# Additions a whole batch behind, picks two batches ahead, and one ring unit less in a graph-attention kernel

### What does this kernel compute?

```python
xn = _layernorm(x)
h = (xn @ W).reshape(n, 8, 32)
a1 = sum(h * attn_l, -1); a2 = sum(h * attn_r, -1)
e = leaky_relu(a1[src] + a2[dst], 0.2)
ex = exp(e - segment_max(e, dst)[dst])
alpha = ex / segment_sum(ex, dst)[dst]
gnn = segment_sum(h[src] * alpha[:, :, None], dst) + bias
x = x + gnn + mix(xn)          # mix: normalized q, k; k2^T v; projection
x = x + ffn(_layernorm(x))     # top 2 of 8 experts, 256 -> 512 -> 256, layer norm
```

### What does the change do?

The additions of a batch's two steps are both done in the following batch (LAG goes from 1 to 2): the first behind the first scale, the second behind the exponents of the batch after. The step numbers and registers follow that, and the very last addition stands behind the loop. The one-hots have three buffers in place of two, paid for by one unit of the ring: RU goes from 5 to 4 (a unit is 1056 numbers per partition, a one-hot buffer 1024). `pick` is called two batches ahead, behind the first sum of a batch, and writes two PSUM banks in turn (2 and 4); the sums use two banks (0 and 3) in place of three. ScalarE makes the transposed one-hot of the batch after next before it makes the weights of the next.

```diff
-LAG = 1
+LAG = 2
-RU = 5
+RU = 4
-HQ = 2
-MB = [0, 3, 4]
+HQ = 3
+MB = [0, 3]
+PB = [2, 4]
...
+                if b + 2 < NB:
+                    transposed(b + 2, (q + 2) % R3, i + 1 if q < 1 else i + 2)
                 if not last:
                     weights(b + 1, (q + 1) % R3)
-                if b + 2 < NB:
-                    transposed(b + 2, (q + 2) % R3, i + 1 if q < 1 else i + 2)
...
                 pe.wait_ge(hotT_ready, b + 1)
-                wait(pe, u_ready, b)
+                wait(pe, u_ready, b - len(PB) + 1)
                 for j in range(TB):
-                    ins = mm(bank[2][:, j * PARTS * AW:(j + 1) * PARTS * AW], hotT[q][:, j, :],
+                    ins = mm(bank[PB[b % len(PB)]][:, j * PARTS * AW:(j + 1) * PARTS * AW], hotT[q][:, j, :],
...
             pick(0, 0)
+            pick(1, 1)
...
-                last = isinstance(i, int) and i == IT
-                if not last:
-                    pick(b + 1, (q + 1) % R3)
                 for s in steps_of(b):
...
                     ins.then_inc(summed, 1)
+                    if s == 0 and b + 2 < NB:
+                        pick(b + 2, (q + 2) % R3)
                     between(i, q, side, first, s)
...
-                pk = bank[2][:, 0:TB * PARTS * AW].rearrange("p (j k a) -> p j a k", k=PARTS, a=AW)
+                pk = bank[PB[b % len(PB)]][:, 0:TB * PARTS * AW].rearrange("p (j k a) -> p j a k", k=PARTS, a=AW)
...
                 if not begin:
-                    add(-1)
+                    add(-2)
...
+                if not begin:
+                    add(-1)
                 a, e = finished(b)
...
-                add(0)
...
             x2_var(2)
+            tile_last = dve.value_load(t_prog[0:1, (NB + 1) * PR:(NB + 1) * PR + 1], min_val=0, max_val=(NT - 1) * TW)
+            n = STEPS - 1
+            dve.wait_ge(summed, n + 1)
+            a = acc[:, bass.ds(tile_last, TW)]
+            v.tensor_tensor(a, bank[MB[n % len(MB)]][:, 0:TW], a, ALU.add).then_inc(added, 1)
             dve.wait_ge(added, STEPS)
```

More of the change, by code:

```diff
@@ L98 @@
 assert NB == IT * R3 + 1 and NT == FG * NG + 1 and (NT - 1) % R3 == 0 and B_LAST < IT
-assert MS == len(MB) and KS == 512
+assert KS == 512
 assert all(SB * (VAR_AT[g] - 2) - U + 1 == XG[g][1] for g in range(2)) and VAR_AT[1] == NB - 2
@@ L1382, in programs @@
                 for s in range(SB):
-                    v.tensor_scalar(prog[:, 2 - s:2 - s + NB, s], tile_of[:, :, 1 - s], -1.0, float(TW), ALU.add, ALU.mult)
+                    v.tensor_scalar(prog[:, 2:2 + NB, s], tile_of[:, :, s], -1.0, float(TW), ALU.add, ALU.mult)
                 row, over = turn_s[r, :], wrap[r, :]
@@ L1496, in _ @@
                     for s in range(SB):
-                        t = dve.value_load(t_prog[0:1, bass.ds(pair * PR + (PR + 1 if s == 0 else 2 * PR), 1)], min_val=0,
+                        t = dve.value_load(t_prog[0:1, bass.ds(pair * PR + 2 * PR + s, 1)], min_val=0,
                                            max_val=(NT - 1) * TW)
@@ L1547, in program @@
             def program(b):
-                lo, hi = max(0, 1 - b), LAG + 1 if b == NB - 1 else PR - 1
+                lo, hi = SB if b < 1 else 0, SB if b == NB - 1 else PR - 1
                 _, r = nc.values_load_multi_w_load_instructions(
```

### Where does the old version spend its time?

How to read it: one execution, slowest core, us unless ns; L and a number is a source line. 1 busy time by engine, 2 the same in 40 slices (tenths; PEclk the granted TensorE clock), 3 DMA queues, 4 the chain that set the end, 5 groups by cost and what they waited for, 6 DMA issues and landing times.

```text
span 2509.1 us, 32716 instructions
## 1 busy us (share of the span) xinstructions
PE 1958.9 (78%) x8711; PEld 1425.9 (57%) x8711; DVE 1651.2 (66%) x3559; ACT 957.1 (38%) x2085; POOL 1580.0 (63%) x1713
## 2 busy tenths in 40 slices
PE   8577768777777777777677778888887668899998
PEld 6455545555555555555554556666665444577776
DVE  7576766666766666666766767777777887433335
ACT  5433433333333333333333432323233556333332
POOL 5677777777777777777777777777777774000000
PEclk9788898898888888778887988888888878999999
DMA  8455555555555555555555555555655552100000
GB/s 250 132 149 148 149 145 149 146 148 149 147 147 148 148 147 148 144 147 150 148 145 150 144 158 167 163 168 163 170 161 151 138 138 79 41 19 14 17 19 27
DMA packets 164182, 330.66 MB, mean 132 GB/s; under 512 B 35700, under 2 KB 82394, under 8 KB 164014
## 3 DMA queue, kind: packets, MB, share of 16 engines
q0 software_dynamic: 78144, 220.11, 33.1%
q1 hardware_dynamic: 84418, 108.26, 14.4%
q10 hardware_dynamic: 1452, 0.38, 0.1%
HBM read 302.21 MB, written 26.39 MB: 131 GB/s over the span
## 4 chain that ended last, share of the span: by engine, by line
POOL 35%; issue 21%; PE 18%; DVE 8%; DMA 7%; POOLq 5%; ACT 2%; DVEq 2%; SPq 0%; ACTq 0%
POOL work L687 35%; DMA work<-h_tab,cols 7%; PE bank L1221 7%; PE bank L1211 5%; POOLq L680 5%; PE bank L1159 3%; DVE work L1629 2%; PE bank L964 2%; DVE zs L1569 1%; DVE acc L1637 1%; DVEq L1550 1%; DVE a2c L1571 1%; DVE a2c L1574 1%; DVE a2c L1573 1%; ACT work L784 0%
## 5 line engine op out<-in xcount | busy, mean ns | idle before, releaser
L687 POOL DMA_INDIRECT work<-h_tab,cols x1612 | 1528.5, 948 | 503.8 <-issue 469.5
L1159 PE MATMUL bank<-work 128*128 128x264 f32 x3608 | 1083.8, 456 | 10.3 <-DVE work L1629 10.3
L1159 PEld LDWEIGHTS bank<-work 128*128 128x128 f32 x3608 | 793.3, 227 | 193.7 <-issue 31.9
L1629 DVE TENSOR_TENSOR work<-work,bank 128x1024 f32<-128x1024 f32 x451 | 545.9, 1211 | 8.0 <-DVE X L1602 5.8
L790 ACT ACTIVATE bank<-a2c 128x64 f32<-128x64 f32 x226 | 51.5, 228 | 1188.2 <-DVE a2c L1576 1188.2
L1035 PE MATMUL bank<-a2p,work 128*128 x1808 | 94.9, 195 | 427.0 <-ACT work L784 414.8
L1569 DVE TENSOR_REDUCE zs<-bank 128x128 f32<-128x384 f32 x226 | 124.9, 553 | 442.1 <-POOLq L676 441.9
L1035 PEld LDWEIGHTS bank<-a2p,work 128*128 128x128 bf16 x1808 | 76.9, 103 | 514.2 <-issue 507.5
L1463 DVE TENSOR_TENSOR work<-bank,cols 128x1024 f32<-128x1024 f32 x226 | 274.5, 1215 | 0.0
L784 ACT ACTIVATE work<-work,ones 128x1024 bf16<-128x1024 bf16 x226 | 259.5, 1148 | 7.4
L782 ACT ACTIVATE work<-work,pcol 128x1024 bf16<-128x1024 bf16 x226 | 256.0, 1133 | 9.9 <-DMA work<-dst_d 9.9
(11 more groups left out here) (300 smaller groups left out, 1933.7 us busy)
## 6 DMA issues: line engine op xcount, KB each, us to landing
work<-dst_d SPq DMA_DIRECT2D x226, 256.0 KB, 3.8
work<-h_tab,cols POOLq DMA_INDIRECT x1612
h_tab<-acc SPq DMA_DIRECT2D x49, 132.0 KB, 2.7
xnt_d<-qx_c SPq DMA_DIRECT2D x49, 128.0 KB, 2.0
q2t_d<-qx_c SPq DMA_DIRECT2D x49, 128.0 KB, 2.8
out<-wqkv SPq DMA_DIRECT2D x15, 384.0 KB, 2.5
X<-x SPq DMA_DIRECT2D x5, 1024.0 KB, 11.4
qx_c<-xnt_d SPq DMA_DIRECT2D x17, 128.0 KB
```

The lines of the kernel that those rows point to most:

```text
L687: nc.gpsimd.indirect_dma_start(out=work[:, (r * G + g) * TW:(r * G + g + 1) * TW], out_offset=None, in_=h_tab, in_offset=bass.IndirectOffs ...
L1159: ins = mm(bank[MB[n % len(MB)]][:, 0:TW], hot[b % HQ][:, s * G + g, :], M[n % MS][:, g, :], start=(g == 0), stop=(g == G - 1))
L1629: v.tensor_tensor(m, a, ex, ALU.mult).then_inc(msg_ready, 1)
```

### How fast was the old version?

| | before |
|---|---|
| median of 3 runs (lowest to highest) | 2510.52 us (2509.73 to 2513.47) |
| profiled execution, time | 2510.87 us |
| its span | 2509.1 us |
| TensorE (matmul) busy | 1958.9 us, 78% |
| VectorE busy | 1651.2 us, 66% |
| GpSimd busy | 1580.0 us, 63% |
| ScalarE busy | 957.1 us, 38% |
| mean granted clock of TensorE | 0.873 |

### What was expected?

The prediction took GpSimd's stream of 1612 indirect gathers to bound the stretch the change acts on. It summed 2510.5 + 5 (smaller ring) - 2 (present stream losses) = 2513.5 us, 8 times in 10 between 2505 and 2530.

### Faster or slower?

Run time stayed within half a per cent, up by 0.26%.

The changed kernel takes 2518.19 us, the median of 12 runs (2512.11 to 2525.22), against 2512.16 us for the kernel before, also 12 runs (2509.53 to 2515.73). The ratio is 1.0026, with a 95% interval of 1.0017 to 1.0036: slower, by 6.0 us. The profiled execution took 2523.68 us, so its span of 2521.9 us lies some 5 us above that of a typical run, and its losses are somewhat larger than typical ones.

A forecast was written before the change was run, and what follows sets the result against it.

The forecast's parts named there:

- the smaller ring: Ring of four units: GpSimd may run one unit, 5.0 us, less ahead; stalls in the gather stream cost about 5 us.
- 2 us gained: In the gather stream: 2 us won back from its present small losses, set against the ring's cost.
- the slower side of 0.2%: Whole kernel: slower by over 0.2%, chance 0.38; within 0.2% had 0.50, faster by over 0.2% had 0.12.
- the stream of gathers sets the time: GpSimd's 1612 indirect gathers bound the stretch acted on: 403 units of 5.0 us, 2015 us; measured before, 2029.5 us.
- The tail: After the last gather: same order of the last batch's work, one 0.43 us addition moved, so unchanged within 1 us.
- VectorE's shorter waits buy nothing directly: The 77.8 us of waits for TensorE's sums go, but turn into more of VectorE's 442.1 us wait for units.
- How four units cost time: Late stage, two steps sharing a unit: 5.0 us of new unit against some 8 us of work; VectorE trails by 3 us.
- allowance: From VectorE's reduction to the end of the next batch's first scale: estimated 7 us allowed, 5.5 us needed late.
- three to five late batches at 1.5 us: Late trailing batches where two steps share a unit: each stalls the stream by 1.5 us, part of the 5 us.
- ten small ones: Before the late stage: some ten smaller stalls of the stream, counted into the ring's cost of about 5 us.
- My strongest case for the other side: Stream losses of some 10 us come from late additions and picks and vanish while four units suffice: 2503 us.

### Why was the prediction right in its range and mechanism and short on two sizes?

The forecast was 2513.5 us, a little slower than before, as the sum of some 5 us lost to the smaller ring and 2 us gained. Measured are 2518.19 us and 6.0 us over the kernel before: inside the range of 2505 to 2530 us, on the slower side of 0.2%, which had a chance of 0.38 where within 0.2% had 0.50. Both terms came out larger and against each other. So the total missed by 3 us (+6.0 in place of +3.0) where the cost missed by up to 6, and that is in part luck.

**The main cause of the outcome is the ring of four units.** Made alone, in the old order, that change costs 5.2 us. All medians, each with its difference from the kernel before on the same chip; the 95% interval of a difference reaches some 2.4 us to either side:

| order | ring of 5 | ring of 4 |
|---|---|---|
| before | 2511.2 to 2512.2 us | 2516.81 us (+5.2) |
| changed, second addition behind the exponents | 2506.18 us (-5.0) | 2518.19 us (+6.0, the change) |
| changed, second addition ahead of them ("early") | 2506.96 us (-4.2) | 2511.25 us (-0.4) |
| the last, with a filler behind the exponents: 0.3 us of VectorE's work per batch that changes nothing | not run | 2517.55 us (+6.4) |

In the changed order the fifth unit is worth 11 us (from -5.0 to +6.0), and 4 us with the second addition ahead of the exponents. Both kernels of that order with five units ran with two one-hot buffers in place of three. The order with four units and two buffers was not run, so these two figures belong to the unit and the buffer together.

**That the stream of gathers sets the time was right.** In the profiled executions of all seven kernels the last gather ends between 2099.6 and 2117.8 us, and from there to the end it is always 402.6 to 404.5 us. The tail moved by 1.5 us, where I had allowed 1.

**That VectorE's shorter waits buy nothing directly was right.** It lost 75.9 us of waits before its additions, and waited 22.9 us more for units.

**How four units cost time was right in kind.** The prediction said that where two steps share a unit a batch brings only one new unit, VectorE trails, and the stream stalls. A trailing batch has a late first scale, and GpSimd then waits for a place in the ring. The place with the longest wait but one in the changed kernel, in its timeline (the rows between are left out):

```profile
1702.18 0.56 DVE L1570 TENSOR_REDUCE zs<-bank 128x128 f32<-128x384 f32 x1 [4.39 <-POOLq L677]
...
1704.53 3.86 PE L1158 MATMUL bank<-work 128*128 128x264 f32 x8 [4.54 <-DVE acc L1638]
...
1705.15 1.21 DVE L1630 TENSOR_TENSOR work<-work,bank 128x1024 f32<-128x1024 f32 x1
...
1708.88 0.54 DVE L1570 TENSOR_REDUCE zs<-bank 128x128 f32<-128x384 f32 x1
...
1713.18 0.95 POOL L688 DMA_INDIRECT work<-h_tab,cols  x1 [0.30 <-issue]
...
1714.00 1.11 PE L1106 MATMUL bank<-kvw,k 128*128 128x256 f32 x4
...
1715.15 0.42 DVE L1683 TENSOR_TENSOR X<-X,bank 128x256 f32<-128x256 f32 x1 [4.08 <-PE bank L1106]
...
1716.01 1.21 DVE L1630 TENSOR_TENSOR work<-work,bank 128x1024 f32<-128x1024 f32 x1
...
1718.00 0.94 POOL L688 DMA_INDIRECT work<-h_tab,cols  x1 [3.87 <-DVE work L1630]
```

The scale that starts at 1716.01 ends at 1717.22, and 0.78 us later GpSimd starts unit 325. Without a stall that gather would have started at 1714.43 (1713.18 + 0.95 + 0.30), so the scale had to end by 1713.65. For the plain batch at 1702.18 the same reckoning one unit earlier (unit 324, due at 1709.44) gives 1708.66, an allowance of 6.5 us from the reduction; I had estimated 7. It took 4.2 us and fits. The next batch brings one new unit, so its reduction starts at 1708.88 because VectorE is busy until then, and only 4.8 us are left. Its own work, 8.3 us less the wait of 4.1, would just have fitted. In the late stage the same happens without such a wait: from the reduction at 2051.49 to the end of the first scale at 2057.17 it is 5.7 us, and unit 391 waits 2.46 us, 2.2 over the usual, where I had reckoned 1.5.

The Trainium skill, in "Perfetto Trace Analysis", section "DMA Instruction — SWDGE (GPSIMD)", says that the profiled end of such a gather is the end of making its descriptors, not of moving the data. The trace agrees: the last gather of unit 321 ends at 1699.13 us, and VectorE is released for it at 1702.18, 3.05 us later.

**The price of the ring was the term that was sized too low.** I had about 5 us for it. With the old order it was 5.2 us; with the changed order it was 11 us. The sum itself was short: three to five late batches at 1.5 us are 4.5 to 7.5 us before any smaller ones. And the place was wrong. Of the 21 late first gathers of the changed kernel only two, 2.2 us together, stand in the late stage with the divisions (behind 1935 us); nineteen, 16.8 us together, stand before it, where I had counted ten small ones and put the larger losses late.

The slack behind the reduction is so short that tenths of a microsecond decide. A filler of 0.3 us of VectorE's work behind the exponents took the kernel with the early addition from 0.4 us under the kernel before to 6.4 us over it; with five units the place of the whole addition made no difference that shows (2506.18 against 2506.96 us). The prediction counted how many batches trail, and took the time between exponents and scale for fixed. That addition by itself doesn't explain why the ring costs more in the changed order: the kernel before has one between the exponents and the next scale as well (that of the batch's first step), and from the reduction at 1701.78 us to the end of the first scale it takes the same 4.2 us. What makes up the difference between 5.2 and 11 us stays open; the waits of the next paragraph are a part that is seen.

**A wait that I had not seen made the two longest gaps.** The late addition frees the PSUM bank late: TensorE stood 4.54 us until at 1704.53 the bank was added. Its granted clock, 1.00 until 1702.0 us, was 0.50, the 1.2 GHz level, from 1703.0 to 1712.0 us; TensorE had computed nothing since 1700.0. Eight matmuls of a sum took 3.86 us where they take 1.94 at the full clock. The product of the mixing branch came at 1714.00, and VectorE waited 4.08 us for it (4.58 us at unit 366, the longest gap). With the addition ahead of the exponents TensorE stood as long at this place (4.54 us) and ran at the same 0.50, but one sum less was left to it: VectorE waited 1.94 us, and unit 325 1.70 us in place of 3.87. Over all places the longest such wait was then 2.1 us. That mechanism is read from the trace. What it has of the total is open: the filler kernel loses the 6 us without it, but with work that the changed kernel doesn't have.

**The gain was also sized too low.** I had 2 us; with the ring at five the changed order gives 5.0 us, both kernels having five units and two one-hot buffers. In the profiled executions some of the gain shows in gaps before gathers other than the first of a unit: 7.9 us before, 3.0 us in the changed order with five units, 4.5 us in that order with the early addition. The nine such gaps in the kernel before stand at the second gather of units whose numbers leave 3 when divided by 25 (78, 128, 178, 253 and so on to 378), and so do the eight of the other two kernels with five units. In the kernels with four units they stand where 2 is left when divided by 26. So they seem to hang on a place in GpSimd's program and not on data. Which of the reorderings shortens them, and why, was not tried and stays open. My strongest case for the other side, that ten microseconds of losses in the stream vanish (2503 us), was thus about half true (5.0 us with five units), and four units did not suffice for it.

### What carries over to other kernels?

Where one engine's stream bounds a kernel and a ring lies between it and its consumer, work out the time from the wake of the consumer to its first release, and compare it with what the ring allows, for the batch that trails and not for the mean one. Here 6.5 us stood against 4.2 to 5.7 us, and only 4.8 us for a batch that trailed; then 0.3 us more decided over 6 us in 2500. Where the slack is that short, work between the wake and the release is better placed behind the release or ahead of the wake, and buffers for other engines should not be paid for with the ring of the engine that sets the time.

### What did the runs show that I had not expected?

Work of 0.3 us per batch, on an engine that waits 400 us and more for data, cost 6.8 us with four units. With five units that filler was not run; there, moving the addition of 0.4 us out of the same place changed nothing that shows. And the idle time of TensorE before its sums (393.0 us after, 10.3 before) cost nothing by itself: the changed kernel with a ring of five has 390.9 us of it and is the fastest of all. Much of it is not new but moved: before, TensorE stood 414.8 us before its picks until ScalarE was ready, after 135.2 us.
